# A value bias moved from TensorE to GpSimd, and an expert bias laid out over 128 partitions

**Profiler page.** The page is one execution under the profiler, slowest core; times in us unless marked ns, Lnnn a source line. Parts: engine busy times, 40 slices in busy tenths (PEclk is TensorE's granted clock), DMA queues, the critical chain, the costliest instruction groups (busy, mean ns, idle before and its releaser), DMA issues.

```text
span 494.0 us, 11124 instructions
## 1 busy us (share of the span) xinstructions
PE 464.6 (94%) x3633; PEld 437.5 (89%) x3633; DVE 371.9 (75%) x644; ACT 321.4 (65%) x582; POOL 273.9 (55%) x246
## 2 busy tenths in 40 slices
PE   7699999999999999986999999999999999999991
PEld 7588899989898994976999999999999999999981
DVE  5968799999998773882787787887877777556670
ACT  1557788888888865011776666666666666679980
POOL 2308699999999800177235555555555544456222
PEclk9989999999999999998999999999999999999997
DMA  7406345463639009962112222212222222231100
GB/s 257 164 5 251 129 158 226 148 234 139 243 135 332 1 29 324 349 195 75 33 17 46 43 38 42 41 34 42 42 42 40 42 32 34 33 44 30 16 3 2
DMA packets 28402, 50.53 MB, mean 102 GB/s; under 512 B 3618, under 2 KB 23028, under 8 KB 26324
## 3 DMA queue, kind: packets, MB, share of 16 engines
q1 hardware_dynamic: 20884, 40.83, 23.5%
q0 software_dynamic: 7488, 9.32, 11.3%
HBM read 41.74 MB, written 9.31 MB: 103 GB/s over the span
## 4 chain that ended last, share of the span: by engine, by line
PE 49%; DMA 1%; DVE 1%; issue 1%; POOLq 0%; ACT 0%; POOL 0%; DVEq 0%; ACTq 0%
PE bank L1409 22%; PE bank L1371 18%; PE bank L1388 5%; PE bank L1354 2%; PE bank L1414 2%; DMA out<-y_sb,add_now 1%; DMA x_rows<-xn_dram,gather_now 1%; POOLq L65 0%; DVE h_lo L1127 0%; DVE w_lo L1102 0%; DVE w_lo L1082 0%; DVE h_hi L1125 0%; ACT w_hi L521 0%; POOL x_rows L470 0%; ACT y_sb L731 0%
## 5 line engine op out<-in xcount | busy, mean ns | idle before, releaser
L486 POOL DMA_INDIRECT out<-y_sb,add_now x39 | 71.2, 1827 | 108.9 <-ACT y_sb L731 89.4
L433 POOL TENSOR_TENSOR z<-z,relu_part 128x1024 f32<-128x1024 f32 x32 | 106.5, 3348 | 2.8 <-ACT relu_part L547 2.5
L721 ACT ACTIVATE h_full<-bank,b_cols 128x256 f32<-128x256 f32 (+1 forms) x184 | 69.5, 444 | 50.4 <-DVE h_lo L1127 48.2
L521 ACT ACTIVATE w_hi<-w_sb 128x1024 fp32r x76 | 78.1, 1058 | 15.4 <-PE bank L1371 13.7
L1409 PE MATMUL bank<-w_hi,h_hi 128*128 128x256 f32 x304 | 86.6, 285 | 0.9 <-DVE w_lo L1102 0.9
L1409 PE MATMUL bank<-w_lo,h_hi 128*128 128x256 f32 x304 | 86.0, 283 | 0.0
L1409 PE MATMUL bank<-w_hi,h_lo 128*128 128x256 f32 x304 | 85.9, 283 | 0.0
L1255 PE MATMUL bank<-v_hi,pt_hi 128*128 128x256 f32 x256 | 77.9, 304 | 4.5 <-DVE pt_lo L876 2.7
L1371 PE MATMUL bank<-xt_hi,w_hi 128*128 128x256 f32 x256 | 74.6, 291 | 0.0
L1371 PE MATMUL bank<-xt_hi,w_lo 128*128 128x256 f32 x256 | 73.1, 286 | 0.0
L1371 PE MATMUL bank<-xt_lo,w_hi 128*128 128x256 f32 x256 | 73.1, 285 | 0.0
(11 more groups left out here) (197 smaller groups left out, 1072.1 us busy)
## 6 DMA issues: line engine op xcount, KB each, us to landing
adj_sb<-adj SPq DMA_DIRECT2D x16, 1024.0 KB, 4.8
w_sb<-L_ffn_W SPq DMA_DIRECT2D x16, 512.0 KB, 5.6
w_sb<-L_ffn_W SPq DMA_DIRECT2D x8, 1024.0 KB, 11.9
x_sb<-x SPq DMA_DIRECT2D x4, 512.0 KB, 5.3
out<-x_sb SPq DMA_DIRECT2D x4, 512.0 KB, 6.5
xn_dram<-xn SPq DMA_DIRECT2D x4, 512.0 KB, 5.3
x_rows<-xn_dram,gather_now POOLq DMA_INDIRECT x39, 2.9
out<-y_sb,add_now POOLq DMA_INDIRECT x39, 3.9
```

Of the source, the lines that this page charges most:

```text
L433: pool.tensor_tensor(z[:, par, cols], z[:, par, cols], relu_part[:, cols], ALU.add)\
L486: pool.indirect_dma_start(out=out, out_offset=bass.IndirectOffsetOnAxis(ap=add_now[:, par, h:h + 1], axis=0), in_=y_sb[:, par, h, :], in_o ...
L521: return act.activation(dst, src, ACT.Copy)
L721: act.activation(h_full[:, b % 2, i * n:(i + 1) * n], h_bank[k][:, i * n:(i + 1) * n], ACT.Relu, bias=b1_cols[:, bass.ds(e * FB + m * b + ...
```

**Old kernel.**

- median of 3 runs: 494.42 us (492.6 to 495.38)
- the profiled execution, its span: 494.0 us
- PE / DVE / ACT / POOL busy, of the span: 94% / 75% / 65% / 55%
- mean granted TensorE clock: 0.982
- 100 to 150 us: PE / POOL busy: 48.13 / 49.51 of 50 us
- 300 to 480 us: PE / POOL busy: 179.50 / 86.68 of 180 us

**Reference program.**

```python
def _L0_gnn_ref(h, adj, W, a_w, a_b, fc_w, fc_b):
    ...
    att = jax.nn.softmax(e, axis=1)
    return att @ (h @ fc_w + fc_b)          # each row of att sums to 1

def _L0_ffn_ref(x, Wg, bg, W1, b1, W2, b2):
    ...                                     # w: the weights of the two chosen experts, 0 elsewhere
    h = jax.nn.relu(jnp.einsum('nd,edf->enf', xf, W1) + b1[:, None, :])
    y = jnp.einsum('enf,efd->end', h, W2) + b2[:, None, :]
    out = jnp.einsum('ne,end->nd', w, y)

x = x + _L0_gnn_ref(_layernorm(x), adj, ...)
x = x + _L0_ffn_ref(_layernorm(x)[None], ...)[0]
```

**Modification.** The value bias leaves the value tiles. Since every row of `att` sums to 1, it is added to `x_sb` on GpSimd instead, one tile of 128x256 at a time, after both engines have normalised x and before GpSimd's first attention work; VectorE waits for all 16 additions before its attention steps. The bias is loaded to all partitions by one DMA, and its rounding and its row of ones go. The expert bias's tiles `b2_rows`, `b2_parts`, `b2_choice` and `b2_select` get 128 partitions in place of 40, the new ones zero.

```diff
-    B2K = 32 + E
-    FCK = 33
+    B2K = P
...
-        fcb_raw = spare("fcb_raw", [FCK, D])
-        fcb_parts = spare("fcb_parts", [FCK, D], F32R)
-        ones_r = spare("ones_r", [FCK, P], F32R)
+        fcb_rows = spare("fcb_rows", [P, D])
...
-        SMALL = 6
+        SMALL = 5
...
-            sp.wait_ge(bias_zero, 1)
-            sp.dma_start(fcb_raw[0:1, :], fc_b.unsqueeze(0)).then_inc(small_in, 16)
-            sp.dma_start(fcb_raw[32:33, :], fc_b.unsqueeze(0)).then_inc(small_in, 16)
+            sp.dma_start(fcb_rows[:, :], fc_b.unsqueeze(0).to_broadcast([P, D])).then_inc(small_in, 16)
...
-            sp.dma_start(b2_rows[32:B2K, :], b2).then_inc(late_in, 16)
+            sp.dma_start(b2_rows[32:32 + E, :], b2).then_inc(late_in, 16)
...
-            pool.memset(fcb_raw[:, :], 0.0).then_inc(bias_zero, 1)
...
-            pool.tensor_copy(ones_r[:, :], ones[0:FCK, :]).then_inc(one_rows, 1)
             pool.wait_ge(small_in, 16 * SMALL)
-            pool.wait_ge(one_rows, 1)
-            pool.tensor_copy(fcb_parts[:, :], fcb_raw[:, :]).then_inc(bias_hi, 1)
-            pool.wait_ge(bias_hi, 1)
-            pool.tensor_tensor(fcb_parts[32:FCK, :], fcb_raw[32:FCK, :], fcb_parts[32:FCK, :].bitcast(F32),
-                               ALU.subtract).then_inc(bias_ready, 1)
-            pool.wait_ge(bias_ready, 1)
             pool.wait_ge(proj_step, 2 * DB)
...
-            pool.tensor_tensor(b2_parts[32:B2K, :], b2_rows[32:B2K, :], b2_parts[32:B2K, :].bitcast(F32),
+            pool.tensor_tensor(b2_parts[32:32 + E, :], b2_rows[32:32 + E, :], b2_parts[32:32 + E, :].bitcast(F32),
                                ALU.subtract).then_inc(b2_lo, 1)
             pool.wait_ge(b2_lo, 1)
+
+            pool.wait_ge(xn_even, T // 2)
+            pool.wait_ge(xn_odd, T // 2)
+            for t in range(T):
+                pool.tensor_tensor(x_sb[:, t, :], x_sb[:, t, :], fcb_rows[:, :], ALU.add).then_inc(x_biased, 1)
...
+            vec.wait_ge(x_biased, T)
             for t in range(0, 2):
                 attention(t, t % 2, t // 2)
...
-                    pe.matmul(value_bank[t % 4][:, 0:DX], left[:, b, t * P:(t + 1) * P], right[:, b, :],
-                              start=(n == 0), stop=False)
-                pe.matmul(value_bank[t % 4][:, 0:D], ones_r[:, :], fcb_parts[:, :], start=False, stop=True)\
-                    .then_inc(v_psum, 1)
+                    mm = pe.matmul(value_bank[t % 4][:, 0:DX], left[:, b, t * P:(t + 1) * P], right[:, b, :],
+                                   start=(n == 0), stop=(n == len(passes) - 1))
+                mm.then_inc(v_psum, 1)
...
-            pe.wait_ge(one_rows, 1)
-            pe.wait_ge(bias_ready, 1)
```

More of the change, by code:

```diff
@@ L256, in graph_attention_experts @@
         s2_psum = sem("s2_psum"); s2_ready = sem("s2_ready")
-        bias_zero = sem("bias_zero"); bias_hi = sem("bias_hi"); bias_ready = sem("bias_ready")
+        x_biased = sem("x_biased")
         v_psum = sem("v_psum"); v_hi_ready = sem("v_hi_ready"); v_ready = sem("v_ready")
@@ L274, in graph_attention_experts @@
         b2_selected = sem("b2_selected")
-        tables = sem("tables"); experts_known = sem("experts_known"); one_rows = sem("one_rows")
+        tables = sem("tables"); experts_known = sem("experts_known")
         pool_passed = sem("pool_passed")
```

**Forecast.** TensorE was taken to bound the value and expert stages, GpSimd the attention stage. 494.4 - 4 (value bias) + 0.5 (additions) - 7.5 (expert bias) = 483.4 us; predicted 483.5 us, 480 to 488.5 in 8 of 10 cases.

**Outcome.** Faster: a run takes 1.4% less time than it did.

The changed kernel takes 487.14 us (median of 4 runs, 486.11 to 488.24) beside 494.09 us for the kernel before: a ratio of 0.986, interval 0.9832 to 0.9889, or 6.9 us less. The profiled execution spans 486.5 us, and its mean granted TensorE clock is 0.976 (before: 0.982). Forecast were 483.5 us and a range of 480 to 488.5: the time lies in the range, but the gain is 7 us where 11 were summed up.

The account below looks back on a forecast made before the run.

Parts of the forecast that it names:

- The expert bias: Expert stage: with 128 rows the matmul pair keeps the ordinary pitch, gaining 0.28 to 0.38 us at each of 23 tiles.
- the first term: Expert stage: the bias matmul over 128 rows in place of 40 gains 6.4 to 8.7 us, say 7.5.
- the second term: Value and attention stages: moving the value bias to GpSimd wins 4 us and loses 0.5 us to the additions.
- the gain of 4 us: Value stage: 8 us of TensorE freed; GpSimd's 3.67 us idle before row tile 2 shrinks, counted as 4 us.
- The additions: GpSimd before its attention work: 16 additions, 13.6 us, fit the 13.90 us idle; 0.5 us charged.
- The way to end slower: Additions miss the gap, 13.6 us land on GpSimd's chain, expert matmul keeps its price: about 504 us; slower 0.03.

**Why the gain was 7 us and not 11.**

The main cause of the measured outcome is the expert bias on 128 partitions. With that half alone the kernel took 486.47 us, a ratio of 0.9855, as much as the whole change (0.986); with the value half alone it took 493.36 us, a ratio of 0.9994, interval 0.9979 to 1.0009. The forecast of 483.5 us had counted 7.5 us for the expert bias and 3.5 for the value bias (4 won, 0.5 lost to the additions). That 487.14 us still lies within its range, 480 to 488.5, is owed to the first term and to the width of the range; the second term came to nothing.

**The expert bias: right.** The prediction said that matmuls over 40 rows between matmuls over 128 cost more than their ordinary pitch, and that 128 rows would remove 6.4 to 8.7 us, say 7.5. The half alone gave 7.2 us by its times, and 6.5 us lie between the first and the last bias matmul of the traces, 0.28 us for each of 23 tiles. TensorE is busy throughout this stage (179.50 of the 180 us from 300 to 480 us in the kernel before), so what it saves reaches the end. Two matmuls over 40 rows took 0.64 us from the matmul before to the transpose behind, over 128 rows they take 0.36, though they multiply three times as many rows. The Trainium skill's TensorEngine Tiling (Array Packing), section Tiling Modes, Key Properties, says that a change of tiling mode drains TensorE; the widened starts before and behind the matmul over fewer rows agree with it. No run here shows the mode itself.

**The value bias: the gain of 4 us was mis-sized.** The prediction saw that 8 us of TensorE work go, and took the gain from the 3.67 us for which GpSimd waited before row tile 2, and a little more. That wait is no measure: what ends it is a chain over several engines, and VectorE was close behind TensorE in it. From the first row of scores to the last value part the kernel before took 21.51 us, with TensorE busy for 20.38 and VectorE for 18.65. With TensorE at 13.29 us and no late GpSimd (eight additions in place of 16) the same stretch took 19.62 us, VectorE busy for 18.73 of them. So 1.9 us of the 8 were there to win in these traces. The times agree: with the bias matmuls gone and no additions at all the kernel took 485.56 us, 0.9 us less than with the expert half alone, and with eight additions 484.33 us, 2.1 less. Two extra matmuls for each value tile, 3.8 us of TensorE work, on the kernel without additions left the time as it was (ratio 0.9834 beside 0.9837), and in the trace the stretch grew from 19.98 to 21.14 us, by 1.2: most of TensorE's work had stopped mattering. With 2.8 us of VectorE's work taken out (a mask and an add-and-maximum of 1.57 and 2.28 us became 0.62 and 0.41) the ratio fell to 0.9782. But that kernel's trace shows only 0.3 us of it in this stage, and its shorter executions (480.1 to 481.3 us) are those at a granted clock of 0.988 to 0.991, and the kernel with eight additions and all of VectorE's work spanned 481.3 us at 0.990. So whether VectorE alone sets the stage stays open.

**The additions: their price was mis-sized.** The prediction had 16 x 0.85 = 13.6 us, in a gap of 13.90 us, for 0.5 us. Away from VectorE's wide operations over SBUF an addition takes 0.7 us, less than that, and all would have fitted (16 x 0.7 = 11.2 us). But four of them fell on such operations and took 1.72 or 2.77 us, the sum became 17.27 us, and GpSimd began its attention work at 39.79 us where 34.49 was to be had without additions. The times show 1 to 2 us for it, with intervals that overlap: without the additions the ratio is 0.9837 (0.982 to 0.9853), with only eight, which end in time, 0.9816 (0.9791 to 0.9842), with all sixteen 0.986 (0.9832 to 0.9889). That is as much as the value matmuls gave. The late start is not the whole of it: with the value half alone the additions took 15.16 us, GpSimd began at 36.56 us, 0.2 us later than before, and that kernel gained nothing either. What else holds it back was not found.

**The clock, which the prediction left out.** Freed of the bias matmuls TensorE waits for the value parts (1.93 and 2.68 us), and the granted clock in the changed kernel is 0.82 between 40 and 56 us, where it was 1.00 before. A wait alone does not bring this: with eight additions TensorE waited 2.56 and 2.92 us and the clock stayed at 1.00. Nor is it the changed kernel's alone: between 16 and 40 us the kernel before had 0.86, the changed one 0.93. Two kernels with the same instructions up to there, the one without additions and the one that also relieves VectorE, began their scores at 31.57 and 33.47 us, with clocks of 0.93 and 0.86 between 16 and 40 us. GpSimd's last attention step came 1.7 us earlier in the changed kernel than before, and 1.2 of these were gone at the first bias matmul, behind a stretch (220 to 250 us) where the clock was 0.89 and not 0.94. The kernels with eight additions and with none, 481.3 and 484.2 us in the trace, differ by 2.9 us, of which 1.35 is an earlier first row of scores and 0.9 lies between GpSimd's last attention step and the first bias matmul. So single traces differ with the clock by as much as the value half could win, and what the clock cost the changed kernel was not separated.

**The way to end slower** was that the additions miss their gap and the expert matmul keeps its price. Half of it came true: the additions overran, but cost 1 to 2 us and not 13.6, since most of them still lay in the gap.

**What to carry to other kernels.**

A matmul over few rows between matmuls over all rows is priced by the distance of the starts around it, not by its own duration; padding its operands with zeros to 128 rows can make it cheaper where TensorE is the limit. Before work is taken off the busiest engine of a stage, compare the busy time of every engine in that same stretch: its length less the busy time of the second busiest, here 21.5 - 18.7 = 2.8 us, bounds the gain (1.9 us came), whatever the work removed amounts to. Before a microsecond or two between two traces is called a gain, compare the granted clocks of their stretches and the spread of the times. A gap on GpSimd is to be filled by durations measured beside the VectorE operations that lie in it.

**What the runs showed of the hardware.**

- A GpSimd addition of 128x256 takes 0.7 us beside VectorE's subtractions that read one operand from PSUM (22.55 to 27.2 us in the changed kernel), and 1.72 to 2.77 us on top of VectorE's masks and add-and-maximum operations over 2048 columns in SBUF; VectorE's two masks lengthen as well, from 2.35 to 3.04 us.
- TensorE's granted clock fell to 0.50, that is 1.2 GHz in place of 2.4, in stretches whose place changed from trace to trace, and the starts then lay 0.22 us apart, not 0.12. In the changed kernel it fell after a wait of 1.93 us; with eight additions TensorE waited 2.56 us in the same stage and kept 1.00.
